# A second inflow placed behind the first scan step, the gates' turn split from the expert bias product, and the second layer's keys widened by two engines

### What does this kernel compute?

```python
# layer 0
x = x + mamba(layernorm(x))              # conv of 3, softplus steps, scan over 64 tokens, 256 channels x 16 states
x = x + cross_attention(layernorm(x), ctx)   # 16 heads of 64, masked and causal
x = x + moe_silu(layernorm(x))           # 8 experts, top 2, inner 256
# layer 1
q, k, v = split(layernorm(x) @ Wqkv + bqkv)  # 16 heads of 8
x = x + attend(rope(q), rope(k), v, causal) @ Wproj + bproj
x = x + cross_attention_bias(layernorm(x), ctx)
xt = layernorm(x)
h = relu(einsum('td,edh->teh', xt, W1) + b1)     # 8 experts, inner 512
y = einsum('teh,ehd->ted', h, W2) + b2
x = x + einsum('ted,te->td', y, gate)            # gate: softmax over the top 2, zero elsewhere
```

### What does the change do?

Four things are edited. In stream 0 the first two scan steps take their own inflow directly ahead of them, and inflows run one step ahead only from the third scan step on. The step `expert_bias` becomes two, `gate_turn` (transpose and copy) and `expert_bias` (product and addition), with one expert's down product between them; VectorE's addition comes one expert later. The widening of the second layer's self attention keys into 4 head slots is done for two slots by VectorE and for two by ScalarE, and TensorE waits for both. Three semaphores of the projections become one counter. All four engines' `TURNS` are new; among other things TensorE issues two key projections of stream 1 before the second spread of stream 0, and ScalarE copies the turned context before its first decays and the second half of those keys behind the decays of the fifth step. `WARM` has 23 fills in place of 26, and the 7 that stood ahead of `spread` stand ahead of stream 1's first `keys0`.

```diff
         if 1 <= i <= E and (m == 1 or i == 1):
             steps.append(("act", t, m, i - 1))
         if m == 1 and i == GATE_SLOT - 1:
-            steps.append(("expert_bias", t))
+            steps.append(("gate_turn", t))
         if i >= 2:
             steps.append(("down", t, m, i - 2))
+        if m == 1 and i == GATE_SLOT - 1:
+            steps.append(("expert_bias", t))
         if m == 0 and 1 < i <= E:
             steps.append(("act", t, m, i - 1))
     return steps
...
             steps.append(("copy_c", t, s // 2))
             if s // 2 + 1 < STEPS // 2:
                 steps.append(("spread", t, s // 2 + 1))
-        if t == 1 or s == 0:
+        if t == 1 or s < AHEAD_FROM:
             steps.append(("inflow", t, s))
-        if t == 0 and s + 1 < STEPS:
+        if t == 0 and s == AHEAD_FROM:
+            steps.append(("inflow", t, s))
+        if t == 0 and AHEAD_FROM <= s < STEPS - 1:
             steps.append(("inflow", t, s + 1))
         steps += [("scan", t, s), ("weigh", t, s)]
         if t == 0 and s == RING:
...
 
 TURNS = {
     "tensor": (
-        3, 1, 1, 3, 3, 1, 1, 2, 2, 2, 4, 1, 7, 1, 4, 5, 2, 1, 2, 1, 4, 4, 1, 1, 3, 1, 1, 3,
+        3, 3, 1, 1, 3, 1, 1, 2, 2, 2, 4, 1, 7, 1, 4, 5, 2, 1, 2, 1, 4, 4, 1, 1, 3, 1, 1, 3,
         1, 1, 9, 1, 1, 2, 1, 1, 1, 2, 2, 3, 2, 4, 2, 1, 2, 1, 2, 3, 1, 1, 1, 1, 2, 3, 2, 1,
-        3, 1, 1, 1, 2, 2, 3, 4, 1, 2, 2, 1, 1, 1, 1, 2, 3, 2, 1, 2, 1, 2, 2, 17, 1, 1, 1, 1),
+        3, 1, 1, 1, 2, 2, 3, 4, 1, 2, 3, 1, 1, 1, 1, 2, 3, 4, 1, 2, 2, 1, 1, 17, 1, 1, 1, 1),
     "scalar": (
-        4, 1, 1, 2, 4, 2, 1, 1, 2, 2, 2, 3, 1, 1, 1, 1, 3, 1, 1, 1, 1, 1, 2, 3, 2, 1, 2, 1,
-        4, 1, 1, 1, 2, 1, 1, 1, 1, 1, 2, 1, 1, 3, 1, 4, 2, 1, 2, 1, 1, 2, 2, 2, 5, 1, 2, 2,
-        1, 2, 3, 1, 1, 6, 1, 8, 1, 1, 2, 3),
+        2, 1, 3, 1, 4, 2, 1, 1, 1, 1, 1, 1, 2, 4, 1, 1, 1, 1, 3, 1, 1, 1, 1, 1, 2, 3, 2, 1,
+        2, 1, 3, 1, 1, 1, 2, 1, 2, 2, 3, 1, 1, 3, 1, 1, 1, 3, 2, 1, 2, 1, 1, 2, 2, 2, 5, 1,
+        1, 1, 1, 4, 2, 1, 3, 2, 1, 1, 1, 4, 1, 8, 1, 3),
     "gpsimd": (
-        10, 6, 3, 4, 3, 1, 5, 1, 1, 1, 1, 1, 3, 4, 1, 2, 1, 4, 1, 1, 2, 5, 1, 1, 4, 7, 3),
+        10, 6, 2, 4, 4, 2, 6, 1, 3, 1, 1, 3, 1, 3, 1, 1, 1, 4, 2, 6, 2, 3, 2, 3, 3, 1, 1),
     "vector": (
-        18, 1, 2, 1, 1, 1, 4, 8, 1, 2, 3, 1, 2, 5, 4, 1, 4, 1, 1, 6, 4, 1, 3, 1, 1, 3, 1, 1,
-        11, 1, 1, 3, 3, 1, 3, 2, 4, 2, 11, 1, 1, 5, 6, 5, 1, 2, 3, 8, 2, 1, 3, 1, 1, 8, 3,
-        1, 1, 7, 1, 1, 1, 1, 3, 1, 1, 9, 6, 2, 3, 2, 1, 2, 4, 3, 2, 1, 2, 2, 1, 2, 1, 11, 1,
-        10, 1, 3, 1, 1, 1, 1),
+        10, 1, 10, 1, 3, 1, 2, 1, 1, 9, 4, 1, 1, 5, 4, 1, 4, 1, 1, 2, 1, 4, 3, 1, 2, 1, 2,
+        4, 9, 1, 4, 3, 3, 1, 3, 2, 2, 1, 3, 1, 9, 1, 2, 5, 6, 3, 1, 4, 3, 6, 2, 3, 2, 1, 1,
+        1, 1, 7, 3, 2, 1, 7, 2, 1, 2, 1, 2, 9, 5, 2, 4, 1, 2, 3, 3, 3, 1, 3, 3, 3, 1, 11, 1,
+        4, 1, 6, 1, 2, 1, 1, 1, 1),
 }
 
 
...
 
 
 WARM = {
-    ("norm", 0, 1): 1,
     ("out1", 0, 1): 1,
     ("probs", 0, 0, 0): 6,
     ("project1", 0): 2,
     ("scores0", 0, 0): 1,
-    ("scores1", 0, 2, 0): 1,
-    ("spread", 0, 1): 7,
     ("turn_out", 0, 2): 1,
     ("up", 0, 1, 0): 2,
-    ("context", 1, 0): 1,
-    ("keys0", 1, 0): 1,
+    ("keys0", 1, 0): 7,
     ("out1", 1, 1): 1,
     ("out1", 1, 2): 1,
+    ("values1", 1, 2, 0): 1,
 }
 WARM_START, WARM_TURN, WARM_INPUT, WARM_CONV = 9, 1, 2, 0
 WARM_COLUMNS = 512
...
 
                 pe.wait_ge(loaded["attn1"], 16)
                 pe.wait_ge(xT_ready[t], 4)
-                for c, b, done in ((1, 0, k1_done), (0, 2, q1_done)):
+                for c, b in ((1, 0), (0, 2)):
                     mm(at(t, b, P), w_qkv1[:, c * D:(c + 1) * D], xT[:, cols(t)])
-                    mm(at(t, b)[:, P:2 * P], w_sw1[:, c * D:(c + 1) * D], xT[:, cols(t)]).then_inc(done[t], 1)
-                project_values(BANKS * t + 3, xT, w_qkv1, (2 * t, 2 * t + 1)).then_inc(v1_done[t], 1)
+                    mm(at(t, b)[:, P:2 * P], w_sw1[:, c * D:(c + 1) * D], xT[:, cols(t)]).then_inc(qkv1_done[t], 1)
+                project_values(BANKS * t + 3, xT, w_qkv1, (2 * t, 2 * t + 1)).then_inc(qkv1_done[t], 1)
...
                     pe.wait_ge(ones_set, ONES + 2)
                 if j == 0 and k == 1:
                     pe.wait_ge(k1_wide[t], 1)
+                    pe.wait_ge(k1_wider[t], 1)
                 elif j == 0:
                     pe.wait_ge(kx_wide[t], 1)
                 elif k == 1:
...
                     ins = mm(at(t, slot % RING)[:, c * P:(c + 1) * P], w_up[:, e, c * P:(c + 1) * P], xT[:, cols(t)])
                 ins.then_inc(up_done[t], 1)
 
+            def gate_turn(t):
+                slot_free(t, 1, GATE_SLOT)
+                pe.wait_ge(gate_w[t], 2)
+                pe.transpose(at(t, GATE_SLOT % RING, P)[0:E], gate[:, t, :], ident).then_inc(b2_done[t], 1)
+
             def expert_bias(t):
-
-                slot_free(t, 1, GATE_SLOT)
-                b = GATE_SLOT % RING
                 pe.wait_ge(loaded["moe1"], 32)
-                pe.wait_ge(gate_w[t], 2)
-                pe.transpose(at(t, b, P)[0:E], gate[:, t, :], ident).then_inc(b2_done[t], 1)
                 pe.wait_ge(gateT_ready[t], 1)
-                mm(at(t, b)[:, P:2 * P], gateT[:, cols(t)], b_2[:]).then_inc(b2_done[t], 1)
+                mm(at(t, GATE_SLOT % RING)[:, P:2 * P], gateT[:, cols(t)], b_2[:]).then_inc(b2_done[t], 1)
 
             def down(t, m, e):
                 if m == 0:
...
                 act.wait_ge(o1T_done[t], k)
                 act.copy(O1T[:, cols(t)], at(t, 3, P)).then_inc(o1T_ready[t], 1)
 
+            def widen(t):
+                act.wait_ge(k1_turned[t], 1)
+                keys = kT1[0][:].rearrange("p (b j) -> p b j", b=GB)[:, 2 * t:2 * t + 2]
+                for h in range(HQ // 2, HQ):
+                    ins = act.mul(Kx[0][:, 2 * t:2 * t + 2, h], keys, kc[:, K_HEAD + h:K_HEAD + h + 1])
+                ins.then_inc(k1_wider[t], 1)
+
             def queries_x(t):
-                act.wait_ge(q1_done[t], 2)
+                act.wait_ge(qkv1_done[t], 4)
                 act.activation(q1[1][:, cols(t)], at(t, 0, P), ACT.Identity, bias=w["b_qkx"][:, 0:1]).then_inc(q1_ready[t], 1)
 
             def gates(t, m):
...
                                              bias=b_1[:, e, c:c + 1])
                     ins.then_inc(h1_act[t], 1)
 
-            def expert_bias(t):
+            def gate_turn(t):
                 act.wait_ge(b2_done[t], 1)
                 act.copy(gateT[:, cols(t)], at(t, GATE_SLOT % RING, P)[0:E]).then_inc(gateT_ready[t], 1)
 
...
 
                 cos = kc[:, K_COS:K_SIN].unsqueeze(1).to_broadcast([P, 2, S])
                 sin = kc[:, K_SIN:K_HEAD].unsqueeze(1).to_broadcast([P, 2, S])
-                dve.wait_ge((q1_done, k1_done)[c][t], 1)
+                dve.wait_ge(qkv1_done[t], 2 - c)
...
                 if c == 0:
                     turned.then_inc(q1_ready[t], 1)
                 else:
-                    mark(turned, "turn", t)
+                    turned.then_inc(k1_turned[t], 1)
 
             def widen(t):
-                after("turn", t)
-                heads = kc[:, K_HEAD:K_IOTA].unsqueeze(1).unsqueeze(3).to_broadcast([P, 2, HQ, S])
-                keys = kT1[0][:].rearrange("p (b j) -> p b j", b=GB)[:, 2 * t:2 * t + 2].unsqueeze(2).to_broadcast([P, 2, HQ, S])
-                dve.tensor_tensor(Kx[0][:, 2 * t:2 * t + 2], keys, heads, ALU.mult).then_inc(k1_wide[t], 1)
+                dve.wait_ge(k1_turned[t], 1)
+                heads = kc[:, K_HEAD:K_HEAD + HQ // 2].unsqueeze(1).unsqueeze(3).to_broadcast([P, 2, HQ // 2, S])
+                keys = kT1[0][:].rearrange("p (b j) -> p b j", b=GB)[:, 2 * t:2 * t + 2].unsqueeze(2).to_broadcast([P, 2, HQ // 2, S])
+                dve.tensor_tensor(Kx[0][:, 2 * t:2 * t + 2, 0:HQ // 2], keys, heads, ALU.mult).then_inc(k1_wide[t], 1)
 
             def values_1(t):
-                dve.wait_ge(v1_done[t], 1)
+                dve.wait_ge(qkv1_done[t], 3)
                 add_values(0, BANKS * t + 3, (2 * t, 2 * t + 1)).then_inc(v1_ready[t], 1)
 
             def quads_of(t, j):
...
             def expert_bias(t):
                 dve.wait_ge(b2_done[t], 2)
 
-                dve.wait_ge(acc_done[t], E + GATE_SLOT - 3)
+                dve.wait_ge(acc_done[t], E + GATE_SLOT - 2)
                 dve.tensor_tensor(x_res[:, t, :], x_res[:, t, :], at(t, GATE_SLOT % RING)[:, P:2 * P], ALU.add).then_inc(b2_added[t], 1)
 
             def down(t, m, e):
...
                     dve.wait_ge(gate_w[t], m + 1)
                 else:
                     dve.wait_ge(acc_done[t], m * E + e)
-                if m == 1 and e == GATE_SLOT - 3:
+                if m == 1 and e == GATE_SLOT - 2:
                     dve.wait_ge(b2_added[t], 1)
                 dve.scalar_tensor_tensor(x_res[:, t, :], at(t, 3, D), gate[:, t, e:e + 1], x_res[:, t, :], ALU.mult, ALU.add).then_inc(acc_done[t], 1)
 
```

More of the change, by code:

```diff
@@ L50 @@
 RING = 3
+AHEAD_FROM = 2
 BANKS = 4
@@ L416, in build @@
```

(14 more changed lines are left out.)

### Where does the old version spend its time?

The page is one execution under the profiler, slowest core; times in us unless marked ns, Lnnn a source line. Parts: engine busy times, 40 slices in busy tenths (PEclk is TensorE's granted clock), DMA queues, the critical chain, the costliest instruction groups (busy, mean ns, idle before and its releaser), DMA issues.

```text
span 155.8 us, 3669 instructions; the slowest of 8 cores (154.7 to 155.8 us)
## 1 busy us (share of the span) xinstructions
PE 144.9 (93%) x1408; PEld 119.0 (76%) x1408; DVE 106.4 (68%) x288; ACT 81.5 (52%) x227; POOL 53.3 (34%) x78
## 2 busy tenths in 40 slices
PE   6998899999997999999998999978999999899993
PEld 2475758886783888989986799766588789798993
DVE  1377978997999994369558956566766574274481
ACT  3297899849859952517621474371364135062600
POOL 6301368832997873136521144423001100100000
PEclk9999999999999999999999999999999999999999
DMA  5999998999200000000000000000000000000001
GB/s 114 208 311 323 348 327 326 365 347 343 94 0 2 4 0 4 0 4 0 0 4 2 0 4 2 0 0 4 0 0 4 0 0 4 2 0 0 0 4 34
DMA packets 2339, 12.40 MB, mean 80 GB/s; under 512 B 393, under 2 KB 1042, under 8 KB 1810
## 3 DMA queue, kind: packets, MB, share of 16 engines
q1 hardware_dynamic: 2320, 12.17, 24.8%
q10 hardware_dynamic: 2, 0.00, 0.0%
HBM read 12.04 MB, written 0.13 MB: 78 GB/s over the span
## 4 chain that ended last, share of the span: by engine, by line
PE 76%; DVE 13%; ACT 4%; issue 4%; POOL 2%; POOLq 0%
PE ps L513 70%; PE ps L700 3%; DVE swept L1152 2%; PE ps L527 2%; DVE ps L1141 2%; POOL swept L1033 2%; DVE scores L1290 1%; DVE row_max L1286 1%; DVE x_res L1371 1%; DVE row_sum L1227 1%; ACT decay L876 1%; DVE xn L1121 1%; DVE scores L1222 0%; DVE row_max L1218 0%; PE ps L771 0%
## 5 line engine op out<-in xcount | busy, mean ns | idle before, releaser
L513 PE MATMUL ps<-xT,pack_moe 128*128 128x128 f32 x256 | 34.2, 279 | 0.9 <-ACT xT L853 0.4
L513 PEld LDWEIGHTS ps<-xT,pack_moe 128*128 128x128 f32 x256 | 30.9, 192 | 2.6 <-issue 2.0
L876 ACT ACTIVATE decay<-late,pack_mamba 128x126 f32<-128x126 f32 x64 | 20.0, 391 | 2.6 <-DVE late L1189 2.6
L1033 POOL TENSOR_TENSOR swept<-swept,c_copy 128x512 f32<-128x512 f32 x14 | 18.1, 1299 | 7.7 <-DVE swept L1152 7.6
L1152 DVE TENSOR_TENSOR_SCAN swept<-decay,ps 128x512 f32<-128x512 f32 x16 | 19.4, 1217 | 1.4 <-ACT decay L876 0.8
L1371 DVE SCALAR_TENSOR_TENSOR x_res<-ps,gate,x_res 128x128 f32<-128x128 f32 x32 | 11.0, 347 | 13.4 <-PE ps L513 13.3
L1001 POOL TENSOR_TENSOR rstd<-mean_var,half 128x1 f32<-128x1 f32 x12 | 6.6, 552 | 39.1 <-DVE mean_var L1113 39.1
L513 PE MATMUL ps<-swept,ident 128*128 128x256 f32 x54 | 14.7, 397 | 1.4 <-POOL swept L1036 0.9
L513 PE MATMUL ps<-pack_moe,pack_front 128*128 128x128 f32 x96 | 14.2, 284 | 0.4 <-DVE x_res L1371 0.3
L513 PE MATMUL ps<-warm 128*128 128x512 bf16 x38 | 13.4, 456 | 1.2 <-DVE warm L1381 1.2
L513 PE MATMUL ps<-pack_moe,swept 128*128 128x128 f32 x96 | 13.6, 278 | 0.8 <-DVE x_res L1371 0.8
(11 more groups left out here) (167 smaller groups left out, 271.8 us busy)
## 6 DMA issues: line engine op xcount, KB each, us to landing
pack_moe<-in_moe SPq DMA_DIRECT2D x1, 4120.0 KB
pack_moe<-in_moe SPq DMA_DIRECT2D x1, 3076.0 KB, 21.7
pack_attn<-in_attn SPq DMA_DIRECT2D x1, 1088.0 KB, 11.8
pack_keys<-in_keys SPq DMA_DIRECT2D x1, 1024.0 KB, 8.6
pack_attn<-in_attn SPq DMA_DIRECT2D x1, 514.0 KB, 22.5
pack_attnx<-in_attnx SPq DMA_DIRECT2D x1, 385.0 KB, 13.5
pack_shape<-in_shape SPq DMA_DIRECT2D x1, 326.0 KB, 9.0
pack_front<-in_w_in SPq DMA_DIRECT2D x1, 260.0 KB, 3.4
```

The source lines that it names most:

```text
L513: return pe.matmul(out_ap, lhsT, rhs, start=start, stop=stop)
L876: ins = act.activation(later(decay[:, s % RING, i, c, :]), later(delta[:, c, cols(t)]), ACT.Exp, scale=a_neg[:, c, n:n + 1])
L1033: pool.tensor_tensor(weighed[:, s % RING], state[:, s % RING], c_rows, ALU.mult).then_inc(hc_done[t], 1)
```

### What were the times without the change?

| | before |
|---|---|
| time, median of 3 runs (lowest, highest) | 164.41 us (157.92, 174.52) |
| the profiled execution's own time | 157.56 us |
| its span, slowest core (all: 154.7 to 155.8) | 155.8 us |
| TensorE busy, weight loads | 144.9 us, 119.0 us |
| VectorE, ScalarE, GpSimd busy | 106.4, 81.5, 53.3 us |
| chain that ended last: TensorE, VectorE, ScalarE | 76%, 13%, 4% |
| granted TensorE clock, every slice | 1.00 |

### Did it help?

Run time went down by 1.0%.

| | before | after |
|---|---|---|
| median of 4 runs (lowest, highest) | 161.16 us (157.63, 174.52) | 159.92 us (156.10, 163.74) |
| the profiled execution's span, slowest core (all cores) | 155.8 us (154.7 to 155.8) | 154.4 us (153.4 to 154.4) |
| TensorE, VectorE, ScalarE, GpSimd busy | 144.9, 106.4, 81.5, 53.3 us | 144.7, 106.0, 82.6, 53.4 us |
| chain that ended last: TensorE, VectorE, ScalarE | 76%, 13%, 4% | 71%, 13%, 10% |

Two of the four executions behind the median of after, 163.61 and 163.74 us, ran with two or four cores at a granted clock of 0.92 (and one of 174.68 us in the experiments with two cores at 0.83) and the other two took 156.10 and 156.22 us, so the medians don't compare the kernels. The ratio of after to before is 0.9897, with a 95% interval of 0.9855 to 0.9940.

What follows compares the result with a forecast made beforehand. TensorE was taken to bound the kernel, busy 144.9 of 155.8 us. Savings of 0.4 + 0.65 + 0.2 + 0.1, about 1.3 us, from the profiled 157.56 us gave 156.3 us, range 154.8 to 158.2 us.

Steps and rivals of the forecast that it cites:

- the fills: Warm-up fills on TensorE, 26 become 23: two outside the early stage go, one comes, 0.24 us each; 0.2 us saved.
- the widening: Widening of keys, 0.68 us on VectorE, falls by half; no TensorE wait named on it; 0.1 us saved at most.
- the early term: First scan steps: TensorE fills its 1.07 us hole, but VectorE's scans and inflows set the stage's end; 0.4 us saved.
- The gates, 0.65 us: Copy of turned gates, both streams: down products fill two TensorE holes of 0.34 us, both on the path; 0.65 us saved.
- The way to slower: Second inflow behind first scan delays every later inflow 0.65 us, another 1.07 us hole opens: 159.3 us; over 2% slower, 0.04.

Runs made afterwards that it cites:

- the last turns alone: Kernel before with an expert's products behind stream 1's value and output products, a fill added, one down product behind the last normalisation; 157.07 us, ratio 0.9978.
- the early part alone: Kernel before with second inflow behind first scan, stream 1's keys and fills ahead of second spread, context copy ahead of decays; 157.40 us, ratio 0.9994.

### Why was the prediction near in its size and wrong in its time and in its terms?

**The main cause.** The kernel became about 1% faster (ratio 0.9897, interval 0.9855 to 0.9940) because holes of TensorE, where one of its own transposes was followed directly by the matmul that needs ScalarE's copy of it, were filled with an expert's down product. Counted on each core from VectorE's first product of delta and u to the end of the output store's issue, the change takes 1.14 us out of 139.76. With the split of the gates' turn alone it is 0.58 us (the kernel took 156.95 us against 157.4, ratio 0.9968), with the last turns alone 0.34 (157.07 us, ratio 0.9978), with the early part alone 0.22 (157.40 us, ratio 0.9994, not told apart from 1 by the timed runs); 0.58 + 0.34 + 0.22 = 1.14.

**The sum, 1.3 us, was near the 1.14 that the traces show, but by errors that cancelled, which is luck.** Two terms, the fills and the widening, 0.3 together, are worth next to nothing, and the early term is too large by 0.18; a term of 0.34 was not seen at all.

**The time, 156.3 us with a range up to 158.2, was missed by the median of 159.92.** The two lower of the four times, 156.10 and 156.22 us, lie beside the 156.3. The ratio forecast was 156.3 / 157.56 = 0.992, and 0.9897 was measured. The step that failed is the base: the range was drawn around the profiled execution's 157.56 alone, though the three times of before, 157.92 to 174.52 with a median of 164.41, showed that a median of few runs can lie several us above it.

**"I count 0.4 us" in the early stage: mis-sized, it is 0.22.** The hole of 1.07 us of TensorE was indeed not worth its length, and the last scan step of stream 0 ends 0.41 us sooner, the size that was said. The reason given, that TensorE fills the hole and VectorE's scans set the end of the stage, does not fit the rows. VectorE's third scan starts 0.79 us sooner, but the inflow of the fourth then waits 0.49 us for TensorE's third spread, which comes only 0.36 us sooner, both counted from the product of delta and u: TensorE's hole did not close, it shrank from 1.07 to 0.70 us. A later inflow waits for TensorE too, 0.48 us before and 0.54 after. So the 0.41 follows TensorE's order, and that it met the 0.4 is luck. This is read from the rows; no run takes it apart. Then the same turns put VectorE's weighing of the last state, 0.42 us, ahead of stream 1's splitting of B and C. With that weighing alone put back the second stream's product of delta and u starts 0.18 us sooner and the kernel ends 0.11 us sooner. The step that failed is to take the end of the scan for the end of the stage. Whether the rest was lost to one thing or several was not taken apart.

**The gates, 0.65 us: nearly right, 0.58 measured.** Behind stream 1's gates, where the chain that ended last is on TensorE alone for 10.51 us, the whole 0.34 us and 0.07 more came back: 0.41. The 0.07 are there because idle time understates such a hole: from the start of the transpose to the start of TensorE's next product it is 0.62 us before and 0.11 with the split, 0.51 less, of which the products behind give back 0.10. In stream 0 only 0.18 of 0.34 did, with the split alone. There the product that was to fill the hole waited itself for an addition of VectorE, which cost about 0.04, and 0.10 was lost ahead of the next expert's up products; why, and where the rest went, stays open. The hole before lay between two rows that need each other's engine, ScalarE's copy and TensorE's product; in its place TensorE takes a product that was ready. The Trainium skill's page "PSUM — Partial Sum Buffer", section "Engine vs sequencer instructions", says that matmuls start and complete in program order. This case agrees: before, 0.34 us pass behind the gates' transpose although the down product next in the order but one needs nothing of the gates, and with the two exchanged it runs there.

**"Fills ... 0.2 us": failed, it is near 0.** The price, 0.24 us each, was a little high. Seven fills take 1.67 us, of which the last one's own 0.38 is only its length, so (1.67 - 0.38) / 6 = 0.215 us each. The Trainium skill's page "TensorE: Matmul & The Clock Gate", section "Back-to-back issue gap", has N / 2.4 + 2.5 ns for a single full-speed matmul taken by itself, about 216 ns at 512 columns, and the row agrees. The same section's lower figure for a sustained stream of weight loads and matmuls, about 131 ns at 512 columns, differs from these 0.215 us, and the measured figure stands. What failed is that TensorE's time is not the path's time. The fill taken out ahead of stream 0's second attention scores moved the next step that both kernels share from 9.58 us behind the one before it to 9.55, not by 0.215. The one taken out ahead of the first normalisation moved nothing: the next copy of turned rows follows the one before it by 20.53 or 20.54 us in the kernel after and in the kernel with the early part alone, which keeps this fill. And the one that was added lies in a wait for copied probabilities. In the profiled executions the granted clock is 1.00 with 23 fills as with 26.

**"0.1 us at most" for the widening: right as a bound, 0.00 as a value.** With the widening back on VectorE the end is at 138.63, with it split at 138.62, by the count above. The wait that it could shorten did not exist, since TensorE came to the widened keys 0.7 us after they were done.

**The last turns were not in the sum.** The forecast priced the edits that have names and took the new `TURNS` for what goes with them. In the part before stream 1's last experts they hold a move of their own: in the kernel before TensorE turned stream 1's normalised rows and stood 0.45 us until ScalarE had copied them; after, a down product of 0.90 us stands between. The value products come earlier for that: before, VectorE had the rows ready at 134.62 us, 0.91 after that down product had started, so that a transpose ahead of it would have waited. The exchange alone was not run. With the value products moved but the exchange not made the kernel is slower than before (139.97 us against 139.76 by the count above); with it, 139.42.

**The way to slower, 0.65 us lost to every later inflow, did not happen.** With the early part alone the first scan step starts 1.37 us after the product of delta and u instead of 1.66, and the last one ends 0.41 us sooner.

### What carries over to other kernels?

Where an in-order matrix engine turns something that another engine must copy before it can be used, put an independent product between the turn and the use, and look for all such pairs in the view of waits at once; here three such pairs held 0.92 us of the 1.14 (0.58 + 0.34). Price a removed instruction only where the engine's next step waits for nothing else, and price a change of order by walking the order itself, since here the one step without a name was worth more than the early part and the widening together.

### What did the runs show that was not expected?

- From one row of VectorE on, the eight cores of an execution agree within 0.09 us over 139 us, but for the five cores that lost time to a load, and the second such row comes 19.23 us later in the kernel before and 19.23 or 19.24 in the three experiments that leave the early part alone, where timed runs of the kernel before spread by 0.68 us (157.09 to 157.77). Differences of 0.1 us can be read from traces that times can't show.
- The order that fills a hole can make a load critical. With stream 1's keys ahead of the second spread, a core whose keys' weights came late ended up to 0.75 us later (139.37 against 138.62), which 4 of 32 cores did against 1 of 32 in the old order. On a core of the kernel before these weights landed 11.3 us after issue and cost nothing; on core 6 of the kernel after they landed after 11.4 us and cost 0.43.
- The gains of the three parts add up to 0.01 us, and that is partly chance. In the kernel after an order of VectorE that is in none of them makes TensorE wait 0.39 us for normalised rows instead of 0.30, and VectorE's earlier addition at stream 0's gates wins about 0.04: 0.17 us instead of 0.22 is won up to those gates, and 0.56 instead of 0.52 between the two.
